# The one-hot operand of the z matmuls made by one VectorE comparison instead of two ScalarE passes

**Profile.** One profiled execution on the slowest core, in us unless ns is written; L12 is line 12 of the kernel. 1 busy time (PEld: TensorE's weight loads), 2 busy tenths in 40 slices (PEclk: granted clock), 3 DMA queues, 4 the chain that ended last, 5 costly groups with the idle time before them and its releaser, 6 DMA issues.

```text
span 2214.2 us, 27772 instructions
## 1 busy us (share of the span) xinstructions
PE 1098.3 (50%) x7072; PEld 992.8 (45%) x7072; DVE 1332.2 (60%) x2655; ACT 745.5 (34%) x987; POOL 1617.6 (73%) x1629
## 2 busy tenths in 40 slices
PE   4664455444444554444454544444544444454448
PEld 3554444444444444444444444444444444444444
DVE  6575566556556656565656656556655665665555
ACT  3443333333333333333333333333333333333312
POOL 3777777777777777777777777777777777777750
PEclk9987677777666667776666777666667766667765
DMA  5644444444444343444444334444444444443421
GB/s 124 162 106 114 107 100 100 100 101 107 111 108 99 99 100 100 102 116 109 99 99 99 101 101 110 112 103 100 100 100 100 106 112 107 100 100 100 101 54 30
DMA packets 112465, 227.12 MB, mean 103 GB/s; under 512 B 55880, under 2 KB 76156, under 8 KB 102204
## 3 DMA queue, kind: packets, MB, share of 16 engines
q1 hardware_dynamic: 60376, 121.03, 22.5%
q0 software_dynamic: 51584, 105.75, 19.1%
q10 hardware_dynamic: 484, 0.10, 0.0%
HBM read 218.75 MB, written 8.00 MB: 102 GB/s over the span
## 4 chain that ended last, share of the span: by engine, by line
POOL 71%; issue 23%; PE 3%; DVE 1%; POOLq 1%; DMA 1%; DVEq 0%; ACT 0%; ACTq 0%
POOL p_rows L393 71%; PE bank L685 1%; PE bank L693 1%; PE bank L571 1%; POOLq L390 1%; DVE stat L714 0%; PE bank L561 0%; POOLq L391 0%; POOLq L215 0%; DMA p_tab<-th 0%; DMA x_sb<-x 0%; DVE p_rows L715 0%; PE bank L620 0%; DVE stat L713 0%; DVE stat L719 0%
## 5 line engine op out<-in xcount | busy, mean ns | idle before, releaser
L393 POOL DMA_INDIRECT p_rows<-p_tab,src_i x1612 | 1598.4, 992 | 525.2 <-issue 490.9
L620 PE MATMUL bank<-hot,v 128*65 128x96 f32 x3224 | 455.0, 329 | 600.2 <-DVE v L825 600.2
L620 PEld LDWEIGHTS bank<-hot,v 128*65 128x65 f32 x3224 | 440.9, 203 | 606.0 <-issue 317.8
L835 DVE TENSOR_TENSOR z<-bank,p_rows 128x512 f32<-128x512 f32 x403 | 277.3, 688 | 680.4 <-DMA p_rows<-p_tab,src_i 651.1
L612 PE MATMUL bank<-q_win,comb 128*128 128x128 f32 x3224 | 481.0, 312 | 230.5 <-ACT comb L475 204.9
L612 PEld LDWEIGHTS bank<-q_win,comb 128*128 128x128 f32 x3224 | 446.7, 222 | 265.1 <-ACT comb L475 209.5
L489 ACT ACTIVATE th<-z 128x512 f32<-128x512 f32 x403 | 252.5, 627 | 593.1 <-DVE z L835 590.9
L502 ACT ACTIVATE v<-lgb,neg_max 128x20 f32<-128x20 f32 (+1 forms) x81 | 26.7, 330 | 767.8 <-DVE neg_max L865 763.0
L814 DVE SCALAR_TENSOR_TENSOR s<-th,z 128x512 f32<-128x512 f32 x403 | 274.3, 681 | 0.9 <-ACT th L489 0.9
L475 ACT ACTIVATE comb<-comb,ones 96x1024 f32<-96x1024 f32 (+1 forms) x162 | 218.5, 1349 | 2.7
L469 ACT ACTIVATE comb<-dst_b,row_of 96x1024 f32<-96x1024 int32 (+1 forms) x162 | 217.3, 1341 | 0.0
(11 more groups left out here) (106 smaller groups left out, 437.0 us busy)
## 6 DMA issues: line engine op xcount, KB each, us to landing
dst_b<-dst_row SPq DMA_DIRECT2D x80, 960.0 KB, 7.3
p_rows<-p_tab,src_i POOLq DMA_INDIRECT x1612, 2.5
comb<-efT SPq DMA_DIRECT2D x80, 320.0 KB, 7.9
q_win<-q_tab SPq DMA_DIRECT2D x81, 48.0 KB, 8.3
p_tab<-th SPq DMA_DIRECT2D x12, 256.0 KB, 2.3
q_tab<-hot SPq DMA_DIRECT2D x12, 256.0 KB, 2.5
x_sb<-x SPq DMA_DIRECT2D x3, 512.0 KB, 5.4
out<-s SPq DMA_DIRECT2D x12, 128.0 KB, 2.0
```

The costliest lines, as they stand in the source:

```text
L393: pool.indirect_dma_start(p_rows[:, a, t * H2:(t + 1) * H2], None, p_tab, bass.IndirectOffsetOnAxis(src_i[:, a, t:t + 1], 0)).then_inc(gat ...
L620: last = nc.tensor.matmul(ps_part[0:U1, 0:WIN], v[:, t, :], hot[:, a, t * WIN:(t + 1) * WIN], start=(t == 0), stop=(t == T - 1))
L835: nc.vector.tensor_tensor(parts(z, q), ps_z[q][:].rearrange("p (t u) -> p t u", t=TQ), p_rows[:, a, q * 512:(q + 1) * 512].rearrange("p (t ...
```

**Starting point.**

| | before |
|---|---|
| median of 3 runs | 2215.18 us (2213.85 to 2219.13) |
| profiled execution, its own time | 2215.93 us |
| its span in the profile | 2214.2 us |
| GpSimd (POOL) busy | 1617.6 us (73%) |
| VectorE (DVE) busy | 1332.2 us (60%) |
| TensorE (PE) busy | 1098.3 us (50%) |
| ScalarE (ACT) busy | 745.5 us (34%) |
| granted TensorE clock, mean | 0.713 of full speed |
| L469, absolute value, 162 instructions | 217.3 us, mean 1341 ns |
| L475, relu, 162 instructions | 218.5 us, mean 1349 ns |

**Computes.**

```python
h = jnp.maximum(_layernorm(x, axis=-1), 0.0)
msg_in = jnp.concatenate([h[src], h[dst], edge_attr], axis=-1)      # 64 + 64 + 32
messages = act(msg_in @ W1 + b1) @ W2 + b2                          # act is swish
att = softmax(act(msg_in @ Wa1 + ba1) @ Wa2 + ba2, axis=0)          # over all edges
aggregated = segment_sum(messages * att, dst, num_segments=6250)
out = x + act(concatenate([h, aggregated], -1) @ Wu1 + bu1) @ Wu2 + bu2
```

**Modification.** Before, ScalarE made each half in two passes, the absolute value of (receiver minus window start minus row) and relu(1 - that). After, VectorE makes each half in one `tensor_scalar` comparison of `dst_b` with a per-partition scalar, after the logits of quarters 0 and 2. `row_of` now holds window start plus row number instead of its negative, and the reload of `dst_b` waits for the comparisons (`comb_ok`) instead of the absolute values (`abs_ok`).

```diff
@@ -335,7 +335,7 @@
             def load_group(g, a):
                 nxt, nxt2 = following(g)
                 if nxt is not None:
-                    sp.wait_ge(abs_ok, 2 * g + 2)
+                    sp.wait_ge(comb_ok, 2 * g + 2)
                     load_dst_b(sp, nxt)
...
@@ -457,44 +457,14 @@
             act.wait_ge(hT_ok, NB + 1)
             batches(act, copy_h)
 
-            HALF = [(0, 2 * TQ * P), (2 * TQ * P, TG * P)]
-
-            def one_hot_abs(g, a, k):
-
-                c0, c1 = HALF[k][0], min(HALF[k][1], tiles(g) * P)
-                if k == 0:
-                    act.wait_ge(dst_b_ld, 16 * (g + 1))
-                    wait(act, z_done, (g - 1) * NQ)
-                    act.sem_inc(turn, 1)
-                nc.scalar.activation(comb[0:WIN, a, c0:c1], dst_b[:, c0:c1], ACT.Abs, bias=row_of[0:WIN, bass.ds(g, 1)]).then_inc(abs_ok, 1)
-
-            def one_hot_relu(g, a, k):
-
-                c0, c1 = HALF[k][0], min(HALF[k][1], tiles(g) * P)
-                act.wait_ge(abs_ok, 2 * g + k + 1)
-                nc.scalar.activation(comb[0:WIN, a, c0:c1], comb[0:WIN, a, c0:c1], ACT.Relu, scale=-1.0, bias=ones[0:WIN, 0:1]).then_inc(comb_ok, 1)
-
             act.wait_ge(const_ok, 7)
-            act.wait_ge(rel_ok, 1)
-            for k in range(2):
-                one_hot_abs(0, 0, k)
-                one_hot_relu(0, 0, k)
 
             def group(g, a, units=False):
-                nxt = following(g)[0]
                 for q in range(tiles(g) // TQ):
                     act.wait_ge(z_ok, g * NQ + q + 1)
                     wait(act, s_ok, (g * NQ + q - 1) * 3 - 2)
                     act.sem_inc(turn, 1)
                     nc.scalar.activation(th[:, (q + a) % 2], parts(z, q), ACT.Tanh, scale=0.5).then_inc(th_ok, 1)
-                    if nxt is not None:
-                        if q == 0:
-                            one_hot_abs(nxt, 1 - a, 0)
-                            one_hot_relu(nxt, 1 - a, 0)
-                        if q == 2:
-                            one_hot_abs(nxt, 1 - a, 1)
-                        if q == 3:
-                            one_hot_relu(nxt, 1 - a, 1)
                 act.wait_ge(negm_ok, g + 1)
                 wait(act, part_done, g)
                 act.sem_inc(turn, 1)
@@ -754,7 +724,7 @@
             chain(nc.vector.tensor_reduce(bad1[:, 0:1], back[:, 0:LAST], AX.X, ALU.max))
             dve.wait_ge(baseB_done, 1)
             dve.wait_ge(const_ok, 4)
-            nc.vector.tensor_scalar(row_of[:], ps_small[:, 0:NG], -1.0, row_no[:], ALU.mult, ALU.add)
+            nc.vector.tensor_scalar(row_of[:], ps_small[:, 0:NG], row_no[:], None, ALU.subtract)
             chain(nc.vector.tensor_copy(base[:], ps_small[:, 0:NG]))
             dve.sem_inc(baseB_ok, 1)
             dve.wait_ge(dst_ld, 16)
@@ -824,6 +794,18 @@
                 nc.vector.tensor_reduce(wsum[:, a:a + 1], w, AX.X, ALU.add)
                 return nc.vector.scalar_tensor_tensor(v[:, 0:T, 0:U], s2[:, 0:T, 0:U], 1.0, w.unsqueeze(2).broadcast_to([P, T, U]), ALU.mult, ALU.mult)
 
+            HALF = [(0, 2 * TQ * P), (2 * TQ * P, TG * P)]
+
+            def window_hot(g, a, k):
+
+                c0, c1 = HALF[k][0], min(HALF[k][1], tiles(g) * P)
+                if k == 0:
+                    dve.wait_ge(dst_b_ld, 16 * (g + 1))
+                    wait(dve, z_done, (g - 1) * NQ)
+                nc.vector.tensor_scalar(comb[0:WIN, a, c0:c1], dst_b[:, c0:c1], row_of[0:WIN, bass.ds(g, 1)], None, ALU.is_equal).then_inc(comb_ok, 1)
+
+            window_hot(0, 0, 0)
+            window_hot(0, 0, 1)
             one_hots(0, 0, 0)
             one_hots(0, 0, 1)
             dve.wait_ge(low_ok, 2)
@@ -845,6 +827,8 @@
                     if q == 0:
                         wait(dve, v_ok, g)
                     silu_logits(q, th[:, (q + a) % 2], th_ok, g * NQ + q + 1, s_ok, (g * NQ + q) * 3)
+                    if nxt is not None and q in (0, 2):
+                        window_hot(nxt, 1 - a, q // 2)
                     if q == 1 and not first:
                         add_part(g - 1, 1 - a)
                 dve.wait_ge(s_ok, (g * NQ + T // TQ) * 3)
```

More of the change, by code:

```diff
@@ L179, in build @@
         gath = [[sem(f"gath{a}{q}") for q in range(NQ)] for a in range(2)]
-        (rel_ok, hot_ok, abs_ok, comb_ok) = (sem(n) for n in ("rel_ok", "hot_ok", "abs_ok", "comb_ok"))
+        (rel_ok, hot_ok, comb_ok) = (sem(n) for n in ("rel_ok", "hot_ok", "comb_ok"))
         (z_done, z_ok, th_ok, s_ok, lg_ok, pmax_ok, maxT_done, gmax_ok, maxB_done, negm_ok) = (
```

**Effect.** Slower: a run takes 2.9% more time than it did.

| | before | after |
|---|---|---|
| median of 8 runs each | 2216.77 us | 2280.68 us (2273.29 to 2287.99) |
| span of the profiled execution | 2214.2 us | 2280.5 us |
| GpSimd busy | 1617.6 us | 1686.1 us |
| VectorE busy | 1332.2 us | 1456.7 us |
| ScalarE busy | 745.5 us | 343.1 us |

The ratio after to before is 1.0288 (95% interval 1.0267 to 1.0309): the kernel became 64 us slower.

What follows compares the result with a forecast made beforehand. GpSimd's indirect gathers and their gaps were taken to bound the kernel; from 2215 us, two comparisons costing 0.7 us a group add 56 us in 80 groups, less 5 us for shifted instructions: 2266 us, range 2228 to 2306.

Steps and rivals of the forecast that it cites:

- What bounds the kernel: Chain of waits: GpSimd's indirect gathers carry 71% and the gaps between them 23%, ScalarE 0%; removing ScalarE passes saves nothing.
- The 84 us: Time lost in the kernel before over 1612 gathers: mean 992 ns against 0.94 us undisturbed, stretched by VectorE instructions.
- twice the rate of the two-input form: New VectorE comparisons of 1024 and 1536 columns: half of L798's 1.2 ns a column, so 0.7 and 1.0 us.
- The request 0.12 us after a gather's start: Each gather needs, some 0.12 us after its start, something that certain VectorE instructions hold; read from L798 and one gather.
- The second comparison: 1536 columns, following the L819 that ends at 1013.29, running to about 14.2; the gather of 1013.58 loses 0.5 us.
- The first: 1024-column comparison, taken at any phase of the 1.25 us gather period: costs 0.2 us on average per group.
- The deduction of 5 us: Taken off the added time because shifted VectorE instructions would miss some gathers that they hit before.
- the forecast of 51 us more: Whole kernel: 56 us from the two comparisons less 5 us for shifted instructions, giving 2266 us.
- forecast 56: Gather time lost to both comparisons together: 0.7 us a group, 56 us in 80 groups.
- One belief behind the forecast: A gather needs what VectorE holds only at one moment, some 0.12 us after its start; no size given.

**Why the prediction was right.**

The main cause of the 64 us is that each of the two new VectorE comparisons makes the next indirect gather wait. Gathers issued by GpSimd set the end of this kernel; 155 of the 1612 end about 0.82 us after a comparison does and last longer by 63.4 us in all. That it is not VectorE's work that costs, but what the instruction holds while it runs, is shown by two kernels with the comparison in a slower form with two inputs, which differ in the memory of the second input. With that input in PSUM the kernel took 0.998 times the time before (2223.64 us beside 2228.44 on the same chip), although VectorE was busy 219 us more; with the same input in SBUF it took 1.081 times (2403.73 us). For the fast form of the change it is shown by the ends of the 155 gathers, and by cutting one comparison of each group in two so that its pieces end by the gather's request: with more VectorE work the ratio fell from 1.029 to 1.018.

- What bounds the kernel: named as the gathers, with VectorE and ScalarE off the path. Right. The 84 us that the prediction saw lost in the kernel before come from the rounded 0.94 us; from 0.945 us they are 75 us. The gathers' own time grew by 68.6 us and the span by 66.3 us. The 402 us taken from ScalarE were worth nothing: with the comparisons merely added to the kernel before and ScalarE's passes kept, the ratio was 1.0275 (1.0240 to 1.0309), as for the change, 1.0288 (1.0267 to 1.0309).
- The comparison was taken to run at twice the rate of the two-input form. The prediction read it from two small instructions (20 columns in 235 ns, 96 in 257 to 261) and estimated 0.7 and 1.0 us. Measured 0.74 and 1.01 us: 0.27 us for the extra 512 columns. The two-input form took 1.21 and 1.74 us, 0.53 us for the same columns. The step is right, but the reading bore it only in part: 22 to 26 ns for 76 columns are 0.3 ns a column, and half of 1.2 ns, which came close to the measured 0.53, was a choice that these two instructions do not give. The Trainium skill (VectorE: DVE Perf Modes, Mode 2×_2P) explains such a rate by both SBUF read ports serving one source. The traces agree on the rate.
- The request 0.12 us after a gather's start, and the wait until the VectorE instruction ends. It was read from one pair of instructions and holds in nearly every group: the stretched gathers end 0.81 or 0.82 us after the comparison, which is the undisturbed 0.94 us less 0.12.
- The second comparison, placed on the timeline of the trace before, was to end at 1014.2 and cost 0.5 us; 0.53 us measured. By the prediction's own terms (1.0 us from 1013.29 on) it would end at 1014.3 and cost 0.6 us; that it starts 0.08 us before the recorded end of the instruction ahead of it makes up for that. The first, taken at any phase, was to cost 0.2 us; 0.26 us measured. The phase was in truth fixed: the first comparison started 0.91 us after the start of a gather in almost every group, 0.34 us ahead of the next, and its place in the trace before lies at the same distance. Reading that phase would have been better than averaging; that the average came so close is luck.
- The deduction of 5 us, because moved instructions would miss gathers that they hit before, had the wrong sign. The stretching by all other instructions grew from 75 to 81 us. With the 68.6 us by which the gathers' time grew, the forecast of 51 us more is 18 us short: 11 us by this term and 7 us by the comparisons themselves (63.4 us, forecast 56). The median time grew by 64 us.
- One belief behind the forecast was too simple, though it did not show in it, as the comparisons of the change happen to start after that place: that a gather needs the shared thing only at its request. With each comparison issued one instruction earlier, between two requests, the ratio was 1.033 and not near 1. Started 0.46 us into a gather, the comparison delayed that gather's end by 0.38 us; started at 0.48 us, it waited itself for 0.24 us and then covered the next request. So there are two conflicts, one at about 0.12 and one from about 0.47 to 0.72 us into a gather. Cutting the first comparison into two pieces of 0.47 us, which end by the next request, took the ratio from 1.029 to 1.018 (1.0159 to 1.0204), with more VectorE work than before.

The trace before already told which VectorE instructions hold up a gather. Of the gathers that began under the add of `z` (L835, one input in PSUM, one in SBUF) with at least 0.26 us of it to go, 64 in all, not one was stretched; of the 91 that began so under the silu product (L814, both inputs in SBUF, the same 512 columns), every one was, by 0.24 us in the mean. One of the 64:

```profile
1000.29 0.69 DVE L835 TENSOR_TENSOR z<-bank,p_rows 128x512 f32<-128x512 f32 x1 [4.39 <-DMA p_rows<-p_tab,src_i]
1000.57 0.94 POOL L393 DMA_INDIRECT p_rows<-p_tab,src_i  x1 [0.30 <-issue]
```

**What to carry to other kernels.**

Where indirect gathers issued by GpSimd set the end, a VectorE instruction costs what it holds at the moments when a gather needs it, and not its own length: prefer forms with at most one SBUF input at the plain rate (here the per-partition number as a second input from PSUM: 68% more VectorE time for the comparison, 96.3 us, and no loss), even though the fast form looks better in VectorE's busy time. Where the fast form stays, keep it shorter than the gap between two conflicts (here 0.65 us, from 0.72 us into a gather to 0.12 us into the next, which starts 1.25 us after it) and look up in the timeline at which phase of the gathers it starts; work that ScalarE does off the chain can stay there: taking it away was worth nothing here.

**What the hardware showed beyond that.**

- The two conflicts within a gather are 0.12 us and about 0.47 to 0.72 us after its start. A comparison that came 0.02 us earlier or later changed sides: started at 0.46 us it won and the gather took 1.32 us, started at 0.48 us it lost and took 1.25 us in place of 1.01. The long comparison alone shows both: six that started at 0.43 to 0.47 us won, and all 72 that started at 0.48 us or later lost.
- An instruction with one input in PSUM and one in SBUF (1.74 us long) left the gathers under it at 0.94 us, while one of the same operation and length with both inputs in SBUF made a gather take 2.27 us, even though the second input is one number per partition, read again and again.
